# Two transformer layers on eight cores: who rounds one weight chunk, and the order around layer two's first pair of heads

## The diff under test

The rounding of chunk `qk1_1` goes from GpSimd to ScalarE, after tile 13 of layer one's feed-forward part, and GpSimd's subtraction for it moves up to where GpSimd rounded it. For pair 0 the two score runs follow each other; the query projection of pair 2 goes between two value projections. ScalarE makes the high part of key pair 1 after all four exponentials, and VectorE takes the four row maxima first.

```diff
-    add_qk(1, 1, (sig[2].up, FT + 4))
+    add_qk(1, 1, (sig[2].up, FT + 4), rounds="act")
...
         do_low("qk1_0")
-        do_high("qk1_1")
+        do_low("qk1_1")
         norm_std(7)
         rotate_q(0)
         rotate_first_k()
-        do_low("qk1_1")
         rotate_q(1)
...
-                if s + 2 < HP:
+                if 0 < s < HP - 2:
                     next_qk(s + 2, 0)
                 score(s, 0, 2)
...
                 if s == 0:
                     project_v(3, 2, V1_BANKS[2])
+                    next_qk(2, 0)
                     project_v(3, 3, V1_BANKS[3])
...
-                if s + 1 < HP:
+                if 0 < s < HP - 1:
                     k_high(k, s + 1, None)
...
                 if s == 0:
+                    k_high(k, 1, None)
                     v_out(k, 2, V1_BANKS[2])
...
                 h_out(6)
+                do_round("qk1_1")
...
-            for s in range(HP if k == 3 else 0):
+            if k == 3:
+                for i in range(4):
+                    row_max(0, i)
+                q_low(k, 1, None)
+                recip(0, 0)
+                q_cos(2)
+                k_low(k, 1, None)
+                recip(0, 1)
+                k_cos(2)
+                q_low(k, 2, None)
+            for s in range(1, HP if k == 3 else 0):
                 row_max(s, 0)
...
-                if s == 0:
-                    q_low(k, 1, None)
```

## What the kernel has to compute

```
attn_in = _adaln(x, cond, ln1_w, ln1_b, g1_w, g1_b, b1_w, b1_b)
q = _rope(_heads(attn_in @ wq)); k = _rope(_heads(attn_in @ wk)); v = _heads(attn_in @ wv)
a = softmax(q @ k.T * DH ** -0.5)
x = (a @ v) @ wo + bo + x
```

## The kernel as it stood

| what | value |
|---|---|
| time, median of 3 runs | 389.89 us (389.44 to 430.23) |
| profiled execution: its own time, and its span on the slowest core | 389.87 us, 387.7 us |
| spans of the 8 cores | 383.0 to 387.7 us |
| TensorE busy | 360.8 us (93%) |
| VectorE busy | 290.7 us (75%) |
| ScalarE busy | 234.4 us (60%) |
| GpSimd busy | 227.1 us (59%) |
| chain that ended last | TensorE 72%, VectorE 14%, ScalarE 7% |

### Profiler output for the unedited kernel

How to read it: one execution, slowest core, us unless ns; L and a number is a source line. 1 busy time by engine, 2 the same in 40 slices (tenths; PEclk the granted TensorE clock), 3 DMA queues, 4 the chain that set the end, 5 groups by cost and what they waited for, 6 DMA issues and landing times.

```text
span 387.7 us, 7243 instructions; the slowest of 8 cores (383.0 to 387.7 us)
## 1 busy us (share of the span) xinstructions
PE 360.8 (93%) x2624; PEld 295.2 (76%) x2624; DVE 290.7 (75%) x625; ACT 234.4 (60%) x518; POOL 227.1 (59%) x330
## 2 busy tenths in 40 slices
PE   4498999999999999999999999979999989989987
PEld 3386777777776778999999999757676656888977
DVE  2976489899998982587756988788888975479472
ACT  1257587686787872288455426328888899333372
POOL 4986840032379992379632759777678862263660
PEclk9889999999999999999999999999999999999999
DMA  6952002104034131004200235110101221030000
GB/s 196 257 193 73 1 3 81 41 17 135 14 151 164 58 106 56 2 17 150 83 0 2 58 133 161 58 56 0 54 3 56 67 96 56 2 109 2 2 0 27
DMA packets 8834, 26.53 MB, mean 68 GB/s; under 512 B 1216, under 2 KB 2528, under 8 KB 8800
## 3 DMA queue, kind: packets, MB, share of 16 engines
q1 hardware_dynamic: 8512, 25.87, 20.7%
q10 hardware_dynamic: 288, 0.21, 0.3%
HBM read 25.82 MB, written 0.26 MB: 67 GB/s over the span
## 4 chain that ended last, share of the span: by engine, by line
PE 72%; DVE 14%; ACT 7%; issue 3%; DMA 2%; POOL 1%; SPq 0%; DVEq 0%; ACTq 0%
PE bank L588 34%; PE bank L707 11%; PE bank L694 10%; PE bank L674 8%; PE bank L960 2%; ACT probs L1231 2%; PE bank L889 2%; DMA x<-x_dram 2%; ACT probs L1245 2%; PE bank L931 1%; DVE h_low L1492 1%; DVE h_low L1495 1%; DVE stage L1503 1%; PE bank L947 1%; DVE neg_max L1790 1%
## 5 line engine op out<-in xcount | busy, mean ns | idle before, releaser
L1231 ACT ACTIVATE probs<-bank,neg_max 128x512 f32<-128x512 f32 x96 | 65.8, 699 | 11.8 <-DVE neg_max L1694 11.8
L1694 DVE TENSOR_REDUCE neg_max<-bank 128x1 f32<-128x512 f32 x96 | 61.3, 680 | 8.1 <-PE bank L674 8.0
L1238 ACT ACTIVATE probs_t_or_rot<-bank 128x512 f32<-128x512 f32 x72 | 41.9, 606 | 27.0 <-PE bank L694 27.0
L694 PEld LDWEIGHTS bank<-ident,probs 128*128 128x128 f32 x384 | 42.0, 140 | 16.2 <-issue 7.1
L694 PE MATMUL bank<-ident,probs 128*128 128x128 f32 x384 | 52.6, 278 | 1.5 <-ACT probs_t_or_rot L1238 0.7
L707 PE MATMUL bank<-probs_t_or_rot,v_or_q 128*64 128x256 f32 x384 | 46.7, 385 | 0.2
L588 PE MATMUL bank<-h_high,qk_or_ff_high 128*128 128x256 f32 (+1 forms) x150 | 38.7, 340 | 5.7 <-ACT h_high L1158 4.0
L437 POOL TENSOR_TENSOR qk_or_ff_low<-stage,qk_or_ff_high 128x256 fp32r<-128x256 f32 x56 | 43.0, 798 | 0.5
L1714 DVE TENSOR_SCALAR probs<-probs,recips 128x512 f32<-128x512 f32 x64 | 38.4, 605 | 1.1
L588 PE MATMUL bank<-h_low,qk_or_ff_high 128*128 128x256 f32 (+1 forms) x150 | 36.0, 322 | 2.6 <-DVE h_low L1495 2.6
L707 PEld LDWEIGHTS bank<-probs_t_or_rot,v_or_q 128*64 128x64 f32 x384 | 25.8, 136 | 15.3 <-issue 4.8
(11 more groups left out here) (154 smaller groups left out, 889.4 us busy)
## 6 DMA issues: line engine op xcount, KB each, us to landing
stage<-w_out_dram SPq DMA_DIRECT2D x12, 512.0 KB, 3.4
stage<-w_qk_dram SPq DMA_DIRECT2D x7, 512.0 KB, 5.8
stage<-w_ff_dram SPq DMA_DIRECT2D x6, 512.0 KB, 3.4
stage<-ada_w_dram SPq DMA_DIRECT2D x5, 512.0 KB, 3.2
stage<-w_v_dram SPq DMA_DIRECT2D x4, 512.0 KB, 6.4
stage<-w_xq_dram SPq DMA_DIRECT2D x4, 512.0 KB, 4.0
stage<-ctx_k_dram SPq DMA_DIRECT2D x4, 384.0 KB, 3.5
stage<-ctx_v_dram SPq DMA_DIRECT2D x4, 384.0 KB, 4.4
```

Of the source, the lines that this page charges most:

```text
L694: ins = pe.transpose(bank[TURN_BANKS[i % 2]][:, jt * P:jt * P + P], probs[:, i, jt * P:jt * P + P], ident[:, :])
L1231: act.activation(probs[:, i, :], bank[SCORE_BANKS[i]][:, :], ACT.Exp, bias=neg_max[:, n % 8:n % 8 + 1], scale=1.0, accum_out=sums[:, n % 8 ...
L1238: act.activation(probs_t(nq)[:, i % 2, :, it * P:it * P + P], bank[TURN_BANKS[i % 2]][:, :].rearrange("p (j i) -> p j i", j=JT), ACT.Copy) ...
L1694: dve.tensor_reduce(neg_max[:, n % 8:n % 8 + 1], bank[SCORE_BANKS[i]][:, :], AX.X, ALU.max, negate=True).then_inc(z.neg_max, 1)
```

## Timing with the edit

New time over old: 0.9933, so faster.

| what | before | after |
|---|---|---|
| time, median of 22 runs each | 390.32 us | 387.98 us |
| ratio after/before, 95% interval | | 0.9933 (0.9914 to 0.9952) |
| profiled execution: its own time, span on the slowest core | 389.87, 387.7 us | 389.15, 387.1 us |
| TensorE busy | 360.8 us (93%) | 363.6 us (94%) |
| VectorE busy | 290.7 us (75%) | 289.9 us (75%) |

The kernel became 0.67% faster, about 2.6 us by the ratio (1.9 to 3.4 us by its interval). The ratio leaves out executions like those of 416.74 to 430.23 us, in which one die ran at a lower granted clock; in the profiled execution of the changed kernel cores 0 to 3 ran their end at a slightly lower one (core 3: 0.975), so the rows of after are those of core 4 (0.996), and what follows compares stretches rather than whole spans.

What follows compares the result with a forecast made beforehand. At the start of layer two's self attention a chain through VectorE was taken to set the time, with TensorE waiting. The sum was 389.9 - 1.2 - 1.0 = 387.7 us, likely between 385.8 and 389.7 us.

Steps and rivals of the forecast that it cites:

- VectorE's operations fall from 0.94 and 0.83 to about 0.42 us: Before layer two's first scores: low parts of h and first query, sine product speed up; 1.2 us of 1.4 counted.
- no engine was full in this stretch: Start of layer two's self attention, about 250 to 266 us: a chain through VectorE sets the time, TensorE waits.
- The early weights: Second weight chunk, layer two: TensorE does not wait for it before 258 us, so earlier arrival gains nothing itself.
- ScalarE's extra rounding: Before ScalarE's next gelu: about 1.07 us, falling mostly into 0.95 us of idling; cost put at nothing.
- The feared late arrival of the chunk: Chunk lands after 237.6 us, ScalarE holds gelu 14, last feed-forward tile slips 2 to 3 us; 390.6 us.
- The new order, which fills TensorE's wait of 1.37 us: Before the third query's projection: scores and a value projection fill TensorE's wait for second key's rotation; 1.0 us.
- TensorE is nearly full from there on: From the second pair's scores, 266.04 us before: the 2.2 us lead should survive to the end.

Runs made afterwards that it cites:

- the split alone: Kernel before with only ScalarE rounding chunk qk1_1 and GpSimd subtracting early, orders around pair 0 unchanged; 388.72 us, ratio to before 0.9971.

## Afterwards

### Why the prediction held in its sum, and which term was too small

The forecast was 387.7 us, 2.2 us less than the 389.9 us that it started from. The kernel took 387.98 against 390.32 us beside it, a ratio of 0.9933 (0.9914 to 0.9952). The trace gives 2.52 us from VectorE's last scaling of h to pair 3's scores (35.42 to 32.90 us, means of 8 cores), and nothing behind them. By the trace the main causes are two that add up: GpSimd's late subtraction no longer slows VectorE on the way to the first scores (1.05 us with that half of the change alone), and the new order around pair 0 takes a wait from TensorE and a backlog from ScalarE (1.47 us with that half alone). That the sum came so near is in part luck. Pair 1's scores, those of the second pair, were to come 2.2 us earlier and came 1.87 us earlier (16.25 to 14.38 us behind VectorE's scaling); the other 0.65 us was gained behind them, where nothing had been counted.

- *VectorE's operations fall from 0.94 and 0.83 to about 0.42 us once GpSimd's subtraction is gone, worth 1.2 us.* Right in its mechanism, and shown; the size was a little too large, 1.05 us. They took 0.41 and 0.42 us. With GpSimd doing four useless subtractions in the old place they took 0.94, 0.95 and 0.83 us again and all of the gain was lost; with GpSimd filling tiles with zeros there they stayed at 0.41 to 0.42 us. The Trainium skill, "SBUF — State Buffer", section "Who interferes with whom", says that a VectorE instruction with two SBUF inputs contends with a GpSimd instruction that reads SBUF, not with one that only writes it. Both runs agree. The three operations shrink by 0.53, 0.54 and 0.41 us, 1.48 in all, but the first scores come only 0.94 us earlier (6.33 to 5.39 us behind VectorE's scaling, on seven of the eight cores). VectorE then waits 0.26 us for the key projection, and on core 4 the first score starts 0.27 us behind the end of ScalarE's high part of the key, instead of 0.10 us, since TensorE is still at the second pair's key projection. A further 0.18 us shows up between pair 0's and pair 1's scores when the split alone is made, where TensorE's wait for the rotation of the second key shrinks from 1.38 to 1.20 us. That no engine was full in this stretch, as the forecast began, was too broad: VectorE was busy for 5.75 of the 6.00 us from 248 to 254 us on core 4 before, TensorE for 4.42 us.
- *The early weights are worth nothing by themselves.* Right: in the run with the useless subtractions the weights were early, and the time from VectorE's last scaling of h to pair 3's scores was 33.95 us, just as with the new order alone (32.90 us with the whole change).
- *ScalarE's extra rounding costs nothing.* Right: it took 1.04 us, and the time from ScalarE's scaling of h before it to its next one was 13.09 us both before and after (medians of 8 cores). The feared late arrival of the chunk, which would have given 390.6 us, did not come: on every core ScalarE rounded it directly behind the work in front of it.
- *The new order, which fills TensorE's wait of 1.37 us, brings pair 1's scores 1.0 us forward, and from there the lead is only kept.* This is the term that was too small: the order is worth 1.47 us. Of that, 0.80 us lies where the forecast put it, in front of pair 1's scores, and it is TensorE's filled wait: with TensorE's order alone put back, 0.79 us of it is gone. The other 0.67 us comes behind pair 1's scores, where the forecast counted nothing. There ScalarE was late, and the others waited for it. Before, ScalarE waited on core 4 for GpSimd's rotation of the second key (1.14 us) and for two row maxima (0.25 and 0.62 us) between pair 0's exponentials. VectorE then waited 0.73 us for ScalarE's high part of the third query, and TensorE's last eight transposes for pair 0 took 1.35 us, after the change 1.09 us; the profile puts that wait down to ScalarE's normalisation, though VectorE's copy out of the bank that they write ended later still. With the four row maxima first and the key's high part last, the four exponentials follow each other; pair 1's first one starts 2.77 us behind its score instead of 3.95 us, and pair 1 takes 9.24 instead of 9.80 us. With VectorE's and ScalarE's new order kept and TensorE's put back, this part of the gain stayed whole (9.23 us). How much of it is VectorE's order and how much ScalarE's was not separated.
- *TensorE is nearly full from there on, so a lead gained in TensorE survives.* Wrong as a reason, though no loss came of it. With TensorE's new order but VectorE's and ScalarE's old one, the 0.79 us gained in front of pair 1's scores was followed by 0.72 us lost behind them (10.54 us in place of 9.82). The lead survives because ScalarE's and VectorE's order moved with TensorE's.

What is not settled is how the 0.72 us lost in that run divide. TensorE waits there for ScalarE's normalised probabilities (0.40 and 0.26 us at the first transposes), but with the split alone it waits for them too, at the later transposes, and none of these waits has been taken away singly.

### What to carry to other kernels

Before counting an engine off the critical path as free, compare an operation of the critical engine with and without it alongside, at the same size: operations of 0.94 us next to one of 0.42 us in VectorE's timeline were worth 1 us here, and no wait in the profile named GpSimd for it. When a wait of one engine is filled, follow the other engines' lists through the next round as well: nearly half of the order's gain lay in ScalarE's and VectorE's queues, and without it most of TensorE's would have been given back. Where whole runs scatter by 1%, the time between two fixed instructions, core by core, tells effects of 0.1 us apart.

### What was not expected of the hardware

GpSimd's reads and writes are not alike to VectorE: zeros written by GpSimd (2.08 us for eight pieces of 128x256) left a VectorE operation on two SBUF tiles at 0.41 us, and subtractions beside it made it 0.94 us. The slowing goes both ways: four subtractions of GpSimd took 3.34 us there and 2.83 us later in the changed kernel, beside a VectorE that read mostly PSUM. In one core of the changed kernel (core 6) VectorE reached the low part of h while GpSimd still did the rotation in front, and that one operation took 0.94 us again. The same collision seems to be left in every core of the changed kernel: the low part of the last h's first half, of the same size, lies beside GpSimd's rotation and takes 0.85 to 0.92 us. No run took that rotation away, so what it costs is not shown. Nor is it always VectorE that pays: before, the low part of the third query met two multiplications of GpSimd; on core 4 it took 1.01 us and these 1.42 us together, on core 0 it took 0.43 us and these 1.71 us.
